# A value path by tokens-stationary products and SBUF transfers, and two of four query maskings on ScalarE, in a fused convolution and window-attention kernel

## The chip, the cores and the metric

One core of a Trainium2 chip runs the whole program. The metric is the device time of one execution in microseconds; less is better. The kernel before takes 12109.98 us in the median of three runs (12109.95 to 12117.94).

## The reference

The input is 32 images of 128 x 128 pixels with 64 channels, fp32. Two layers follow one another, each with a residual and a group norm in front:

```python
x = x + conv3x3(quantize(group_norm(x)), binary_weights) + b                  # layer 0
x = x + proj(concat(local_mixer(xn[..., :32]), global_mixer(xn[..., 32:])))   # layer 1, xn = group_norm(x)
# local_mixer, in windows of 8 x 8 = 64 tokens, 4 heads of 8 channels:
#   q, k, v = xn @ w_qkv.T + b ;  softmax(q k^T / sqrt(8) + pos_emb) @ v
# global_mixer: rfft2, amplitude and phase scaled per channel, irfft2, abs
```

The change lies in the local mixer: in how v gets to the place where the last product reads it, and in how q is masked per head.

## The kernel before, in words

The images go through one hardware loop as a software pipeline: a pass of the loop does layer 1 of image i and layer 0 of image i+1. There are 31 such passes, a first section with layer 0 alone and a last one with layer 1 alone. Each engine has its own instruction stream, written out by hand by the function `program` of its block; engines meet only in counting semaphores, `signal(name, per image)`.

An image has 256 windows, worked in 16 units of 8 pairs of windows (16 windows, 1024 tokens). A unit u goes through these steps, named as in the code:

- `project` (L616, L617): TensorE multiplies the normalised image by the weights of q and k, and by those of v. The 512 columns are tokens, the 128 output rows are channels of two windows.
- `queries_values` (L887, L889) and `keys` (L897) on ScalarE: q, the bf16 head of v and k leave PSUM. `value_rest` (L1233) on VectorE makes the bf16 rest of v; it frees the PSUM slot.
- `queries` (L1242) on VectorE: four copies of q, each multiplied by a 0/1 column that keeps one head, into `qm`. q times k then gives all heads at once.
- `values` (L641): eight bf16 transposes on TensorE turn v to tokens by channels; ScalarE's eight copies (L912) put it into `vt`.
- `scores` (L630): a bf16 product of queries and keys, whose row maxima VectorE takes (L1224); `maxima` (L650) transposes them, ScalarE negates them (L919).
- `weights` (L692, L696) for the two halves of the unit: the fp32 scores again, with the maximum subtracted by a product, exponential on ScalarE (L967), rounding rest on GpSimd (L1395).
- `weigh` (L664): weights times `vt`, with the row sums in two more columns; `normalise` (L1249, L1254) on VectorE; `attended` (L673) transposes back and ScalarE copies to `cat` (L929).

TensorE's order within unit u is: weights(u,0), weigh(u-1,1), pixels of the next image (L519, in units 0 to 2), project(u+2), maxima(u+1), weights(u,1), a convolution block of the next image (L532, in units 9 to 14), attended(u-1), weigh(u,0), scores(u+2), values(u+2). After unit 8 stand the inverse transform of the first half of the channels and the forward transform of the second; after unit 15 the inverse of the second half, the output projection (L768, L683), and the next image's projection of unit 0 with its first forward transform, into which units 0 and 1 are woven. VectorE, ScalarE and GpSimd also carry the spectrum (amplitude and phase, `spectrum(half, step)`) and the norms and quantisation of layer 0, spread over the units.

PSUM is two rings: three slots of 1024 words (`large`) and two of 512 (`small`). A function, `plan_section`, lists all uses in TensorE's order; each use takes the next slot of its ring, and waits for whoever empties the use that had the slot before (`emptied`). `pv`, `ot`, `mt`, `vt` and `stat` share the small ring; the others are in the large one.

SP's queue loads pixels: two transfers of 256 KB per eighth of an image, each waiting for the transposes that free its buffer. ScalarE issues the output transfers.

## Time and profile before

| | |
|---|---|
| median of three timed runs | 12109.98 us |
| span of the profiled execution (its own device time is not given) | 12127.2 us |
| TensorE, VectorE, ScalarE, GpSimd busy | 83%, 69%, 60%, 26% |
| mean granted TensorE clock | 0.942 |
| one pass of the loop (image) | 376.5 us |
| chain that ended last: issue, TensorE, VectorE, ScalarE, GpSimd | 34%, 30%, 16%, 10%, 8% |
| a convolution block of 18 matmuls on TensorE | 3.9 us |
| DMA | 287.8 MB, 24 GB/s |

The table is read from the top: the median is what a change is measured against; the profile comes from one other execution, whose span is 0.14% longer. The busy shares say which engines are full on average, the clock how long TensorE ran at its lower level. The chain gives, for the time that set the end, on which engine it was spent; "issue" is time in which an engine waited for nothing that the profile shows.

### The profile page before, as it was taken

What the parts mean: (1) busy time and instruction counts of PE and PEld (TensorE: products, weight loads), DVE (VectorE), ACT (ScalarE), POOL (GpSimd) and SP (SyncE); (2) the same over time, 40 slices, a digit from 0 to 9 for tenths busy, and PEclk for the clock granted to TensorE, in tenths of its full rate; (3) what the DMA queues carried; (4) which work ended last, traced back from release to release, by engine and by line L of the source; (5) the groups of instructions that cost most, each with busy time, mean ns of one, the idle gap of its engine ahead of it and who ended that gap; (6) DMA issues with size and microseconds to landing.
All of it is one profiled execution on the core that took longest, in us unless ns stands there. A gap on an engine that the chain in (4) does not pass through costs nothing.

```text
span 12127.2 us, 234845 instructions
## 1 busy us (share of the span) xinstructions
PE 10076.8 (83%) x93442; PEld 7659.3 (63%) x93442; DVE 8382.0 (69%) x12233; ACT 7232.8 (60%) x12225; POOL 3142.1 (26%) x1549
## 2 busy tenths in 40 slices
PE   5888888888888888888888888888888888888887
PEld 4666666666666666666666666666666666666666
DVE  5677676676766767767667677676776766767666
ACT  4556665566655666555665556665566655666555
POOL 1222222232222322222222222232222222322223
PEclk9999999999999999999999999999999999999999
DMA  1100111001110011100111100111001110011100
GB/s 37 29 15 15 29 29 29 18 13 29 29 29 21 9 29 29 29 25 5 29 29 29 29 8 22 29 29 29 15 15 29 29 29 16 15 29 29 29 15 15
DMA packets 614470, 287.81 MB, mean 24 GB/s; under 512 B 544656, under 2 KB 547728, under 8 KB 613264
## 3 DMA queue, kind: packets, MB, share of 16 engines
q1 hardware_dynamic: 539536, 136.91, 5.6%
q10 hardware_dynamic: 73728, 134.25, 2.9%
q8 instruction: 827, 13.55, 0.5%
q14 instruction: 379, 3.10, 0.1%
HBM read 136.87 MB, written 134.22 MB: 22 GB/s over the span
## 4 chain that ended last, share of the span: by engine, by line
issue 34%; PE 30%; DVE 16%; ACT 10%; POOL 8%; ACTq 1%; SPq 0%; DVEq 0%; DMA 0%; POOLq 0%
PE large L692 7%; POOL pr L1395 5%; DVE qm L1242 5%; PE large L768 4%; ACT vt L912 3%; PE large L532 3%; DVE bn L1123 2%; PE large L630 2%; PE large L683 2%; PE large L696 2%; ACT pr L967 1%; PE large L553 1%; DVE g L1283 1%; DVE mx L1224 1%; PE large L543 1%
## 5 line engine op out<-in xcount | busy, mean ns | idle before, releaser
L1395 POOL TENSOR_TENSOR pr<-pr 128x1024 bf16<-128x1024 f32 x1024 | 2019.9, 1973 | 6724.1 <-ACT pr L967 6711.3
L692 PE MATMUL large<-qm,ks 128*128 128x256 f32 x8192 | 2733.8, 435 | 87.1 <-issue 87.1
L1242 DVE TENSOR_SCALAR qm<-qs,head 64x512 f32<-64x512 f32 x2048 | 1477.2, 779 | 998.2 <-PE large L696 736.7
L967 ACT ACTIVATE pr<-large 128x1024 f32<-128x1024 f32 x1024 | 1050.4, 1026 | 1503.2 <-PE large L696 1489.7
L692 PEld LDWEIGHTS large<-qm,ks 128*128 128x128 f32 x8192 | 1361.3, 209 | 140.0 <-issue 118.1
L1224 DVE TENSOR_REDUCE mx<-large 128x16 f32<-128x1024 f32 x1024 | 1206.5, 1220 | 311.7 <-PE large L630 297.8
L630 PE MATMUL large<-ks,qm 128*128 128x128 bf16 x8192 | 680.4, 241 | 886.6 <-issue 454.8
L912 ACT ACTIVATE vt<-small 64x128 bf16<-64x128 bf16 x4096 | 1117.1, 273 | 292.1 <-PE small L664 202.7
L696 PEld LDWEIGHTS large<-mt,pick 128*128 128x128 bf16 x8192 | 843.6, 103 | 682.0 <-issue 114.5
L696 PE MATMUL large<-mt,pick 128*128 128x128 bf16 x8192 | 1176.7, 227 | 0.0
L630 PEld LDWEIGHTS large<-ks,qm 128*128 128x128 bf16 x8192 | 571.3, 108 | 941.0 <-issue 845.0
L897 ACT ACTIVATE ks<-large,b_k 32x512 f32<-32x512 f32 x1024 | 699.4, 683 | 655.4 <-PE large L696 647.3
L532 PE MATMUL large<-qp,conv_w 128*128 128x512 bf16 x4608 | 1043.5, 380 | 14.7 <-DVE qp L1145 14.7
L664 PE MATMUL small<-vt,pr 128*128 128x34 bf16 x32768 | 982.5, 177 | 39.5 <-DVE y L1254 36.1
L664 PEld LDWEIGHTS small<-vt,pr 128*128 128x128 bf16 x32768 | 953.1, 97 | 64.8 <-DVE y L1254 46.8
L929 ACT ACTIVATE cat<-small,b_v 64x256 f32<-64x256 f32 x1024 | 482.7, 471 | 538.8 <-PE small L673 525.1
L532 PEld LDWEIGHTS large<-qp,conv_w 128*128 128x128 bf16 x4608 | 439.3, 97 | 511.8 <-issue 18.6
L1152 DVE SCALAR_TENSOR_TENSOR xt<-large,conv_step,xt 128x1024 f32<-128x1024 f32 x256 | 327.6, 1280 | 570.5 <-PE large L532 569.5
L1219 DVE TENSOR_SCALAR planes<-planes 128x1040 int32<-128x1040 int32 x320 | 230.3, 737 | 690.5 <-ACT planes L840 643.1
L1123 DVE BATCH_NORM_STATS2 bn<-xt 128x6 f32<-128x512 f32 x1024 | 642.0, 681 | 24.9 <-ACT xt L804 16.0
L1254 DVE TENSOR_TENSOR y<-small,rz 64x128 f32<-64x128 f32 x2048 | 589.3, 288 | 49.4
L768 PE MATMUL large<-cat,w_p 128*128 128x512 f32 x1024 | 531.2, 651 | 70.6 <-DVE cat L1267 70.6
(137 smaller groups left out, 18938.9 us busy)
## 6 DMA issues: line engine op xcount, KB each, us to landing
gfo<-x SPq DMA_DIRECT2D x512, 256.0 KB, 3.9
out<-planes ACTq DMA_DIRECT2D x512, 256.0 KB, 2.2
qm<-pos_t SPq DMA_DIRECT2D x16, 64.0 KB
ks<-c_eye SPq DMA_DIRECT2D x16, 32.0 KB
xt<-L_conv_W SPq DMA_DIRECT2D x2, 144.0 KB
dft_h<-c_dft_h SPq DMA_DIRECT2D x1, 128.0 KB
inv_h<-c_inv_h SPq DMA_DIRECT2D x1, 128.0 KB
w_p<-proj_t SPq DMA_DIRECT2D x8, 2.0 KB
```

What stands on the lines that cost most here:

```text
L532: last = nc.tensor.matmul(p[:, k * 512:(k + 1) * 512], conv_w[:, t, :], qp[:, w0:w0 + 4, t // 3:t // 3 + H], start=t == 0, stop=t == 8)
L630: last = nc.tensor.matmul(p[:, (2 * a + hp) * 128:(2 * a + hp + 1) * 128], q_hi, k_hi, start=True, stop=True)
L664: last = nc.tensor.matmul(o, words[:, part::2], vt[:, u % 2, vpart, 4 * s + a, hp, :], start=(part, vpart) == (1, 0), stop=(part, vpart) = ...
L692: nc.tensor.matmul(o, ks[:, u % 2, 4 * s + a, :], qm[:, u % 2, 4 * s + a, :], start=True, stop=False)
L696: last = nc.tensor.matmul(o[:, hp * 128:(hp + 1) * 128], pick[:, m * TOK:(m + 2) * TOK], mt[:, u % 2, :], start=False, stop=hp == 1)
L768: last = nc.tensor.matmul(p[:, k * 512:(k + 1) * 512], w_p[:, :], cat[:, w0:w0 + 4, :], start=True, stop=True)
L912: last = act(o[s * 64:(s + 1) * 64, :, b, :, s * 16:(s + 1) * 16], p[b * 64:(b + 1) * 64, part, :, s, :].rearrange("p t (k c) -> p t k c", ...
L967: act(pr[:, s, :, :], slots.get("st", 2 * u + s)[:, :].rearrange("p (a n) -> p a n", a=4), ACT.Exp)\
L1123: last = v.bn_stats(bn[:, 2 * j + k, :], chunk(xt, j)[:, k * 512:(k + 1) * 512])
L1224: v.tensor_reduce(mx[:, u % 2, s * 16:(s + 1) * 16], slots.get("sm", 2 * u + s, nxt)[:, :].rearrange("p (n j) -> p n j", j=TOK), AX.X, ALU ...
L1242: last = v.tensor_scalar(qm[0:64, u % 2, :, h * TOK:(h + 1) * TOK], q, head[:, h:h + 1], None, ALU.mult)
L1395: eng.tensor_tensor(w.bitcast(bf16)[:, 0::2], w, w.bitcast(bf16)[:, 1::2], ALU.subtract)\
```

## The change

v is no longer computed as channels by tokens and then transposed. ScalarE first copies the unit's pixels into token order (`window`, fp32, into `win_units`, or `win_first` for units 0 and 1). Four matmuls then hold 128 tokens each as the stationary operand and stream the 64 columns of the v weights past them, so v comes out as tokens by channels. Its two bf16 parts are written to `vs` (256 columns in place of 512), and four transfers per unit on SP's queue (`place_v`) bring them into `vt`, 64 bytes at a time. The transposes, the eight copies, and the use `vt` of the small ring are gone. `vt` has the ones columns at its two ends, which moves the columns in `weigh` and `normalise`. SP's program now follows the units, so that the transfers stand in its queue between the pixel loads.

Of the four head maskings of q, VectorE does two and ScalarE two (`queries` on ScalarE, after the second exponential of the unit). `scores` waits for both.

```diff
-SMALL = ("pv", "ot", "mt", "vt", "stat")
+SMALL = ("pv", "ot", "mt", "stat")
+VW = 2 + CA
+PVS = PVW + 1
...
-        vs = sb("vs", [128, 2, PAIRS * TOK], bf16)
+        vs = sb("vs", [128, 2, 2, 4 * 2 * CA], bf16)
...
+            def place_v(u, img):
+                r = u % 2
+                eng.wait_ge(dve_v.sem, dve_v.now(img, u + 1))
+                if u >= 2:
+                    eng.sem_inc(sp_gate, 1)
+                    eng.wait_ge(pe_pv.sem, pe_pv.now(img, 2 * u - 2))
+                for b in range(2):
+                    for s in range(2):
+                        eng.dma_start(vt[s * 64:(s + 1) * 64, r, :, :, s, 1:1 + CA]
+                                      .rearrange("p a (t b) c -> p a t b c", b=2)[:, :, :, b, :],
+                                      vs[b * 64:(b + 1) * 64, r, :, :]
+                                      .rearrange("p a (t s c) -> p a t s c", t=4, s=2)[:, :, :, s, :])\
+                           .then_inc(v_in[r].sem, 16)
+            def program(i, layer1, layer0, slots):
+                n = i + 1
+                if layer0:
+                    pixels(0, n)
+                    pixels(1, n)
+                if layer1:
+                    for u in range(UNITS):
+                        if u >= 1 and u + 1 < UNITS and u != MIDDLE + 1:
+                            place_v(u + 1, i)
+                        if layer0:
+                            for j in (*INPUT_AT[u], *INPUT_LATE_AT[u]):
+                                if j + 2 < 8:
+                                    pixels(j + 2, n)
+                        if u == MIDDLE:
+                            place_v(u + 2, i)
...
+                if layer0:
+                    for u in range(2):
+                        place_v(u, n)
...
 # TensorE, project
-                    nc.tensor.matmul(p[:, 512:1024], w_v[:, :], cols, start=True, stop=True).then_inc(pe_qkv.sem, 1)
+                    win = win_first[u] if nxt else win_units
+                    eng.wait_ge(act_win.sem, act_win.now(img, u + 1))
+                    for t in range(4):
+                        last = nc.tensor.matmul(p[:, 512 + 64 * t:512 + 64 * (t + 1)], win[:, 128 * t:128 * t + 128],
+                                                w_v[:, :], start=True, stop=True)
+                    last.then_inc(pe_qkv.sem, 1)
 # TensorE, scores
                     eng.wait_ge(dve_qm.sem, dve_qm.now(img, u + 1))
+                    eng.wait_ge(act_qm.sem, act_qm.now(img, u + 1))
 # TensorE, weigh
-                    eng.wait_ge(act_vt.sem, act_vt.now(i, u + 1))
+                    for wait in placed((v_in[u % 2],), i, u):
+                        eng.wait_ge(*wait)
...
 # ScalarE
+                def window(u, img, nxt):
+                    if u >= 1:
+                        eng.wait_ge(pe_qkv.sem, pe_qkv.now(img, u - nxt))
+                    cols = g2[:, WIN * (u // 2):WIN * (u // 2 + 1), 64 * (u % 2):64 * (u % 2) + 64]
+                    win = win_first[u] if nxt else win_units
+                    act(win.rearrange("p (n w k) -> p w n k", n=PAIRS, w=WIN),
+                        cols.rearrange("p w (n k) -> p w n k", n=PAIRS), ACT.Copy).then_inc(act_win.sem, 1)
...
-                    act(tokens(vs[:, 0, :].rearrange("p (n t) -> p n t", n=PAIRS)),
-                        windows(p[:, 512:1024]), ACT.Copy).then_inc(act_qv.sem, 1)
+                    if u >= 2:
+                        for wait in placed((v_in[u % 2],), img, u - 2):
+                            eng.wait_ge(*wait)
+                    act(vs[:, u % 2, 0, :], p[:, 512:768], ACT.Copy).then_inc(act_qv.sem, 1)
...
+                def queries(u, img):
+                    if u >= 2:
+                        eng.wait_ge(pe_st.sem, pe_st.now(img, 2 * u - 2))
+                    eng.wait_ge(act_qv.sem, act_qv.now(img, u + 1))
+                    q = qs[:, :].rearrange("p (n t) -> p n t", n=PAIRS)
+                    for h in range(2, HEADS):
+                        last = act(qm[0:64, u % 2, :, h * TOK:(h + 1) * TOK], q, ACT.Copy, scale=head[:, h:h + 1])
+                    last.then_inc(act_qm.sem, 1)
...
 # ScalarE, the order in a unit
                         if u in (0, MIDDLE + 1):
+                            window(u + 2, i, 0)
                             spectrum(u // 8, 0)
                         exponentials(u, 0)
-                        if u not in (0, MIDDLE + 1) and u + 1 < UNITS:
-                            values(u + 1, i, 0)
...
                         exponentials(u, 1)
+                        if u + 2 < UNITS:
+                            queries(u + 2, i)
...
+                        if u + 3 < UNITS and u != MIDDLE:
+                            window(u + 3, i, 0)
...
 # ScalarE, the end of a pass
+                    window(0, n, 1)
+                    window(1, n, 1)
                     queries_values(0, n, 1)
                     keys(0, n, 1)
+                    queries(0, n)
                     forward(0, n, 1)
...
 # VectorE
-                    v.tensor_tensor(o, x, v1, ALU.subtract).then_inc(dve_v.sem, 1)
+                    v.tensor_tensor(vs[:, u % 2, 1, :], slots.get("qkv", u, nxt)[:, 512:768], vs[:, u % 2, 0, :],
+                                    ALU.subtract).then_inc(dve_v.sem, 1)
...
-                    for h in range(HEADS):
+                    for h in range(2):
```

## Rows read from the trace of the kernel before

**Rows 1.** The page's first part: busy us, share of the span, instructions of each engine.
```profile
PE 10076.8 (83%) x93442; PEld 7659.3 (63%) x93442; DVE 8382.0 (69%) x12233; ACT 7232.8 (60%) x12225; POOL 3142.1 (26%) x1549
```

**Rows 2.** The waits view, whole run: engine, line, releaser: us, times, longest us.
```profile
PE large L630 <- issue: 454.8, 113, 7.5
...
PE small L650 <- ACT vt L912: 376.7, 354, 4.2
PE large L630 <- DVE vs L1233: 344.3, 153, 6.8
...
PE small L673 <- ACT vt L912: 77.4, 32, 2.4
...
PE small L641 <- ACT cat L929: 52.0, 165, 0.4
```

**Rows 3.** Windows: units 4, 5 and 9, then one image; us, busy by engine, clock, DMA.
```profile
3993.13:4012.67 19.54, 13.15 (x133) 10.17 (x132) 19.10 (x24) 9.03 (x18) 7.99 (x4) 0.76 0.01 1
4012.67:4025.23 12.56, 10.80 (x132) 7.92 (x130) 11.72 (x18) 9.75 (x20) 3.33 (x2) 1.00 0.01 2
...
4122.64:4137.61 14.97, 12.80 (x113) 8.37 (x112) 10.65 (x11) 10.96 (x14) 6.37 (x3) 1.00 0.00 1
...
3931.18:4307.72 376.54, 314.53 (x2921) 239.60 (x2921) 263.68 (x383) 225.93 (x382) 98.61 (x48) 0.94 0.09 24
```

**Rows 4.** Timeline of unit 5: start us, us, engine, line, tiles, count, idle before.
```profile
4016.87 1.02 PE L617 MATMUL large<-g,w_v 128*128 128x512 f32 x2
...
4018.63 0.28 PE L650 MATMUL small<-ident,mx 128*32 128x128 f32 x1 [0.74 <-ACT vt L912]
4018.75 0.60 PE L692 MATMUL large<-qm,ks 128*128 128x256 f32 x2
...
4021.29 1.38 ACT L897 ACTIVATE ks<-large,b_k 32x512 f32<-32x512 f32 x2 [1.45 <-PE large L696]
4021.39 1.67 DVE L1242 TENSOR_SCALAR qm<-qs,head 64x512 f32<-64x512 f32 x4 [0.49 <-PE large L696]
...
4022.70 1.03 ACT L967 ACTIVATE pr<-large 128x1024 f32<-128x1024 f32 x1
...
4023.15 1.31 PE L630 MATMUL large<-ks,qm 128*128 128x128 bf16 x16 [0.66 <-ACT ks L897]
```

**Rows 5.** Timeline of unit 4: all four masks, then their first two, and GpSimd.
```profile
4003.05 6.66 DVE L1242 TENSOR_SCALAR qm<-qs,head 64x512 f32<-64x512 f32 x4
...
4003.05 2.54 DVE L1242 TENSOR_SCALAR qm<-qs,head 64x512 f32<-64x512 f32 x2
...
4003.18 2.14 POOL L1420 TENSOR_TENSOR planes<-planes,mix 128x1040 f32<-128x1040 f32 x1 [3.19 <-DVE planes L1195]
```

**Rows 6.** Lines by form, whole run: busy us, mean ns, idle before.
```profile
L641 PE MATMUL small<-ident,vs 128*128 128x128 bf16 x4096 | 383.1, 245 | 52.0 <-ACT cat L929 52.0
L1233 DVE TENSOR_TENSOR vs<-large,vs 128x512 bf16<-128x512 f32 x512 | 352.3, 688 | 12.0
L887 ACT ACTIVATE qs<-large,b_q 64x512 f32<-64x512 f32 x512 | 348.9, 681 | 40.1 <-PE large L617 31.1
...
L889 ACT ACTIVATE vs<-large 128x512 bf16<-128x512 f32 x512 | 296.9, 580 | 0.0
...
L860 ACT ACTIVATE gfo<-large 128x1024 f32<-128x1024 f32 x128 | 233.8, 1915 | 35.8 <-PE large L595 35.8
```

**Rows 7.** Timeline, TensorE, inverse transform by rows: 32 passes of 128 columns.
```profile
4240.52 3.82 PE L595 MATMUL large<-inv_w,y 128*128 128x128 f32 x32
```

**Rows 8.** Timeline, end of a pass: ScalarE's first copy of the transform, TensorE's next product.
```profile
4286.79 1.03 ACT L831 ACTIVATE y<-large 128x1024 f32<-128x1024 f32 x1
...
4288.11 0.39 PE L564 MATMUL large<-dft_w_re,y 128*128 128x130 f32 x2
```

**Rows 9.** The page's DMA parts: queue of SP (packets, MB, share), its pixel loads.
```profile
q1 hardware_dynamic: 539536, 136.91, 5.6%
...
gfo<-x SPq DMA_DIRECT2D x512, 256.0 KB, 3.9
```

More of the change, by code:

```diff
@@ L141, in build @@
         dve_qm = signal("dve_qm", UNITS)
-        pe_vt = signal("pe_vt", UNITS)
-        act_vt = signal("act_vt", UNITS)
+        act_qm = signal("act_qm", UNITS)
+        act_win = signal("act_win", UNITS)
+        v_in = [signal(f"v_in{r}", 4 * 16 * PAIRS) for r in range(2)]
         pe_sm = signal("pe_sm", 2 * UNITS)
@@ L237, in build @@
         pr = sb("pr", [128, 2, 4, HEADS * TOK])
+        win_units = y[:, 0, PAIRS * 2 * CA:PAIRS * 2 * CA + PAIRS * TOK]
+        win_first = [pr[:, r, 0:2, :].rearrange("p a n -> p (a n)") for r in range(2)]
         rz = sb("rz", [128, 2, PAIRS, 2])
@@ L247, in build, with placed @@
         small = [ctx.enter_context(nc.psum_tensor(f"small{n}", [128, 512], f32)) for n in range(2)]
+        def placed(sems, img, u):
+            return [(s.sem, s.now(img, s.per // PAIRS * (u // 2 + 1))) for s in sems]
         def plan_section(layer1, layer0):
@@ L473, in _ @@
             assert n[0] == 16 * LOADS, n[0] // 16
-            def image(n):
-                for j in range(8):
-                    if j >= 2:
-                        eng.wait_ge(pe_t1.sem, pe_t1.now(n, j - 1))
-                    else:
-                        eng.wait_ge(pe_f1.sem, pe_f1.before(n, 4))
-                    for s in range(2):
-                        w0 = s * HALF + 8 * j
-                        dst = piece[:, j % 2, :].rearrange("p (w s c) -> p w s c", w=8, s=2)[:, :, s, :]
-                        eng.dma_start(dst, d["x"][n, :, w0:w0 + 8, :]).then_inc(x_in[j % 2].sem, 16)
@@ L487, in _, with pixels @@
-            image(0)
-            with eng.Fori(0, B - 1) as i:
-                image(i + 1)
+            def pixels(j, n):
+                if j >= 2:
+                    eng.wait_ge(pe_t1.sem, pe_t1.now(n, j - 1))
+                else:
+                    eng.wait_ge(pe_f1.sem, pe_f1.before(n, 4))
+                for s in range(2):
+                    w0 = s * HALF + 8 * j
+                    dst = piece[:, j % 2, :].rearrange("p (w s c) -> p w s c", w=8, s=2)[:, :, s, :]
+                    eng.dma_start(dst, d["x"][n, :, w0:w0 + 8, :]).then_inc(x_in[j % 2].sem, 16)
@@ new lines, in program @@
+            def program(i, layer1, layer0, slots):
[13 more added lines that the diff above has]
+                            place_v(u + 2, i)
+                else:
+                    for j in range(2, 8):
+                        pixels(j, n)
+                if layer0:
+                    for u in range(2):
+                        place_v(u, n)
@@ L492, in _ @@
+            run(eng, program)
         @block.tensor
@@ L632, in scores @@
                         last.then_inc(pe_sm.sem, 1)
-                def values(u, img, nxt):
-                    eng.wait_ge(*slots.emptied(i, "vt", u, nxt))
-                    p = slots.get("vt", u, nxt)[:, :].bitcast(bf16)
-                    eng.wait_ge(dve_v.sem, dve_v.now(img, u + 1))
-                    for part in range(2):
-                        for t in range(4):
-                            last = nc.tensor.transpose(p[:, (4 * part + t) * 128:(4 * part + t + 1) * 128],
-                                                       vs[:, part, t * 128:(t + 1) * 128], ident_b)
-                    last.then_inc(pe_vt.sem, 1)
                 def maxima(u, img, nxt):
@@ L663, in weigh @@
                                 for vpart in range(2):
[L664 removed]
+                                    last = nc.tensor.matmul(o, words[:, part::2],
+                                                            vt[:, u % 2, vpart, 4 * s + a, :, 17 * hp:17 * hp + 17],
                                                             start=(part, vpart) == (1, 0), stop=(part, vpart) == (0, 1))
```

56 lines of the change are left out of this document (15 added, 41 removed).

## The prediction

> **What bounds the kernel now.** I read the page's first part, then the waits of the whole run, then one pass of the loop (one image) cut into its 16 units with the windows view, then the timelines of a plain and of a bad unit. TensorE is busy 83% [rows 1], so it is the engine to follow, and its idle 2050 us are what can be won. The waits view says who ends them: the largest are the product of scores (L630) and the transpose of the maxima (L650) [rows 2]. The windows show one image as 376.5 us with 314.5 us of TensorE, and the units as unlike: unit 5 takes 12.6 us at clock 1.00, unit 4 takes 19.5 us at 0.76 with almost the same TensorE work [rows 3]. So the lower level of TensorE's clock (1.2 GHz against 2.4) comes after long idles and makes them dearer, while unit 9, idle for 2.2 us in all (14.97 less 12.80), stays at 1.00 [rows 3].
>
> The plain unit [rows 4]: the maxima's transpose waits 0.74 us for the eight copies of ScalarE into vt, which hold its slot of the small ring. After the weights of half 1 (end T, 0.25 us before ScalarE starts the keys at 4021.29), VectorE does four masks in 1.67 us and the rest of v in 0.69, and the scores start at 4023.15, 0.66 us late. The bad unit [rows 5]: the same four masks take 6.66 us. The first runs, then GpSimd has an instruction of 2.14 us, and one mask gets through between each two of GpSimd's; two masks take 2.54 us. Scores wait 5.7 us there.
>
> That is a lock, not sharing: the mask's 2.54 us for two is 0.4 us plus one whole GpSimd instruction [rows 5]. The Trainium skill (SBUF — State Buffer, section "SBUF: two separate sides") says that GpSimd and a VectorE instruction that reads through both ports take the shared port pair in turns, each for its whole instruction, and that ScalarE has ports of its own. The trace agrees, and by that rule the two masks on ScalarE keep their length under GpSimd.
>
> **The change part by part, per image.** All sums go against this execution's span of 12127.2 us. No device time of the profiled execution itself is given; the median of the timed runs is 17.2 us (0.14%) below the span, and I take that off at the end.
>
> (a) vt leaves the small ring: the waits of L650 and L673 on the copies go: 376.7 + 77.4 = 454 us in the run, 14.2 per image [rows 2]. What is late next for the maxima is the row maximum, which the weights and the product ahead of it cover.
>
> (b) The eight transposes of v: L641 is busy 383 us, 12.0 per image [rows 6]; less the overlap of 0.16 us per group (L650 runs 0.28 us and the next matmul starts 0.12 after it [rows 4]) that is 9.4. Their own wait on the slot, 52.0 us in the run [rows 2], is 1.6 per image more.
>
> (c) The v half of the projection: two passes of 512 columns, 0.86 us in all (1.02 less 0.16) [rows 4], become four times two passes of 64 columns, each with its own load of 128 fp32 columns. Below: 0.43 for a pass of 512, an eighth of it for 64, so 8 x 0.054 = 0.43. Above: passes of 128 columns with their own load, 3.82/32 = 0.119 [rows 7], 8 x 0.119 = 0.95. The load sets it more than the columns; I take 0.70: -0.16 x 16 = -2.5 (bounds -6.9 and +1.4).
>
> (d) The overlap: about 19 waits per image end, and each wait that goes gives the 0.16 us back: -3.0.
>
> (e) The scores' wait, the crux. Before it is 880 us in four lines of the waits view, of which the two largest are shown [rows 2]: 27.5 per image. After, ScalarE does two masks behind the keys and the exponential. In unit 5's times: keys from 4021.29, the exponential ends at 4023.73 [rows 4], then two masks. A mask on ScalarE isn't in the trace; nearest are L887 (64x512, a column as operand) 0.68 and L889 0.58 [rows 6]. I take 0.68 (same shape and kind of operand), so 1.36, and 0.1 to hand over: scores at 4025.2, 3.9 us after the keys start. TensorE is ready 1.2 us after it (4023.15 less 0.66), so it waits 2.7 us where it waited 0.66. This is a new wait. Behind the waiting matmul on TensorE stand the weights of the next unit, and for them all else.
> Units 2, 3, 5, 8: 2.7 each, 10.8. Units 0 and 1 have eight more transposes as cover: 1.9 each, 3.8. Unit 4: VectorE saves 6.66 - 2.54 = 4.1 and 0.3 of the rest of v, but TensorE arrives about 2.9 sooner ((a), (b), (c) and less of the lower clock): 5.7 - 4.4 + 2.9 = 4.2. Unit 7 likewise 3.2. Unit 6 (ScalarE late with sizes and table loads) 3.9 in two places. In units 9 to 14 the 18 matmuls of a convolution stand between and cover ScalarE's masks; VectorE is still late behind the spectrum in three of them, by the same reckoning as in unit 4: 1.3 (9), 3.4 (10), 3.3 (12). Sum 34: +6.5 against 27.5.
>
> Rest of v: L1233 halves, 0.69 to 0.42 [rows 6], counted above. The eight copies on ScalarE go and one fp32 window copy of 128x512 comes, 0.58 as L889, or 0.96 as half of the strided L860 [rows 6]; it stands behind the attention output, a unit ahead of the projection that waits for it, beside TensorE's weights, and costs nothing except in unit 9, where ScalarE leads the chain (inside its 1.3), and at the pass's end. The other added waits (the copy of v on the transfer of two units before, the weighing on its own) come after (i).
>
> (f) The end of a pass: ScalarE's copy of the first transform (4286.79) just made it for TensorE's next product at 4288.11 [rows 8]. Ahead of it now come two windows (1.15), two masks (1.36), the projection 0.4 later, less 0.3 of the halved copy: +2.6; the second unit there gets 0.6 back from the copies. +2.0.
>
> (g) With the transposes gone, weights of the next unit wait for the convolution's eviction in units 9, 10, 12: 0.4 each, +1.2.
>
> (h) The clock: fewer long idles in 6 and 9 to 13, new ones of 2.7 us in 2, 5 and 8, which is between unit 9's 2.2 and the long ones. I take -1 (bounds -5 and +9).
>
> (i) Transfers: 4 per unit, 2048 pieces of 64 bytes, 128 on each of 16 DMA engines. Nearest: SP's pixels, 539536 packets for 5.6% of 16 engines, 20 ns each; or all of the 3.9 us to landing over their 64 packets per engine, 61 ns [rows 9]. So 2.6 to 7.8 us plus some 2.6 to land. They start when the weighing of unit u-1 ends (T - 3.9 of unit u) and are needed at T + 0.4 of unit u+1, some 16 us later. Hidden. On SP they stand ahead of the pixels 5 to 7 only in unit 1, whose scores now wait 1.9 us anyway, and ahead of pixels 0 and 1 at the pass's end, needed 6 us later. Nothing; what it costs if the cover goes is rival 3.
>
> Sum: -14.2 - 9.4 - 1.6 - 2.5 - 3.0 + 6.5 + 2.0 + 1.2 - 1 = -22.0 us per image, x 32 = -704. 12127 - 704 = 11423, less 17: 11406. I say 11400.
>
> A rule that speaks against the second part: the Trainium skill (ScalarE: Activation LUTs, "Rules for kernel authors") wants multiplications on VectorE, which is the faster per element. The trace agrees where GpSimd is quiet (0.42 against 0.68), and disagrees where it isn't (2.14 for one mask). By the rule alone the four masks had better stay where they are, and the +6.5 of (e) would not be there.
>
> **The rivals.**
> 1, less won through the clock or the port: each new idle of units 0 to 8 (seven that have none now) is followed by the lower clock, which costs half of a 2.4 us block, 1.2: +8.4, -13.6 per image, 11675. Or the second mask on VectorE still meets one more GpSimd instruction in units 3, 4, 7, 10, 12: 5 x 2.1 = +10.5, 11740. For: 2.7 us is above the idle that unit 9 bore. Against: GpSimd's next instruction comes 2.3 us on, and two masks are through by then [rows 5].
> 2, more won: the masks on ScalarE cost their pitch of 0.5 or the exponential goes ahead sooner, and the spectrum units give back more: -28, 11215.
> 3, slower: the pieces are what bounds. From 0.11 us each (16 us of slack less 2.6, over 128) the weighing of unit u waits for its transfer. At 0.15 us a unit takes 19.2 us of transfers: 16 x 19.2 = 307 against the some 255 of 376.5 us that the units fill now: about +50 per image, 13700; it is slower than before from about 0.13 (266). Against: 61 ns is all that the rows allow for 256 bytes; but no row has 64 bytes from one partition to another, at an odd place.
> 4, the change doesn't do what it says: the maxima still wait, now for another slot of the ring of two. The slot two back is then the weighing's, released by VectorE before its row maximum, which the maxima need anyhow. (a) would be lost: -8, 11860.
>
> **How the numbers follow.** Forecast (11250 to 11560) 0.50, rival 1 0.23, rival 2 0.14, rival 3 0.08, rival 4 0.05. Range 11080 to 11830: it takes in rivals 1 and 2 and most of the bounds of (c) and (h). What this kernel's measurement can tell is about 0.2%. Faster 0.88, same 0.03, slower 0.09.
>
> **What would show it.** In the waits view L650 on vt and L641 are gone; L630 waits longer in sum, and mostly for ScalarE's mask, 2 to 3 us a time, in units 0 to 8; VectorE's two masks take 0.9 us alone and about 2.5 with GpSimd; unit 4 goes from 19.5 to some 15 us, unit 12 loses some 5 us, unit 5 stays near 12. The weighing waits for no DMA. Wrong would be: the weighing (L664) waiting for vt's transfers, a clock mean under 0.92, masks on ScalarE over 0.9 us, or the eight short passes over 1 us.

## The result, and the profile after

The changed kernel takes 11698.26 us (median of 4 runs, 11697.13 to 11702.29) against 12113.96 us for the kernel before in the same session (4 runs). The ratio is 0.9656, interval 0.9642 to 0.967: 416 us less, 13.0 us per image, where 22.0 per image were forecast. It lies inside the range (11080 to 11830) and outside the forecast's own interval (11250 to 11560), at the place of rival 1 (less won through the clock, 11675). The direction and most of the steps hold; the size does not.

The page of the profile after, first part and chain:

```profile
span 11700.5 us, 233139 instructions
...
PE 9951.4 (85%) x92418; PEld 7890.9 (67%) x92418; DVE 7831.4 (67%) x11209; ACT 6977.5 (60%) x9665; POOL 3146.6 (27%) x1551
...
issue 38%; PE 27%; POOL 13%; DVE 12%; ACT 9%; ACTq 1%; SPq 0%; POOLq 0%; DMA 0%; DVEq 0%
```

TensorE is busy only 125 us less than before (9951.4 against 10076.8, [rows 1]), though the transposes that went were 383 us by themselves [rows 6] and the short passes that came are no dearer than the long ones they replace (below). So other TensorE work has become longer. That is the first thing to see, and the page shows it before any timeline does.

The waits view of the changed kernel (engine, line, releaser: us in total, times, longest us); L672 is the scores, L656 the v half of the projection, L602 the second transform, L696 the weighing, L557 the pixels' transposes:

```profile
PE large L672 <- ACT qm L949: 567.1, 239, 3.1
PE large L672 <- DVE vs L1270: 248.6, 127, 3.8
PE large L672 <- DVE qm L1280: 146.8, 49, 4.3
...
PE large L557 <- DMA gfo<-x: 70.1, 66, 3.1
...
PE large L602 <- ACT y L862: 68.0, 49, 1.4
PE large L656 <- ACT pr L915: 64.3, 32, 2.2
...
PE small L696 <- POOL pr L1436: 30.5, 31, 1.2
```

The two waits on vt (454 us, [rows 2]) and the transposes are gone. What is left is one large wait, the scores', 963 us in its three lines: 30.1 per image, where 34 was forecast, and mostly for ScalarE's masks. No line has the weighing waiting for a transfer.

Windows of the changed kernel, columns as in [rows 3]: units 4, 5 and 9 and one image.

```profile
3852.67:3867.86 15.19, 12.35 (x130) 10.03 (x131) 14.61 (x22) 9.97 (x15) 6.54 (x4) 0.84 0.09 10
3867.86:3882.05 14.19, 11.36 (x129) 9.38 (x129) 13.42 (x26) 9.83 (x16) 5.03 (x3) 0.86 0.10 11
3973.36:3987.60 14.24, 12.49 (x111) 8.48 (x110) 9.41 (x9) 12.55 (x18) 6.90 (x3) 1.00 0.00 1
3789.14:4152.68 363.54, 310.95 (x2888) 246.97 (x2889) 247.10 (x350) 217.87 (x303) 98.05 (x48) 0.93 0.15 30
```

Unit 4 goes from 19.54 to 15.19 us, as forecast (some 15). VectorE's two masks take 2.54 us there under GpSimd, where four took 6.66 [rows 5], and the scores' wait falls from 5.66 to 2.84 us; most of the rest is the transposes and the wait on vt:

```profile
3862.90 2.54 DVE L1280 TENSOR_SCALAR qm<-qs,head 64x512 f32<-64x512 f32 x2
```

Unit 5, which was to stay near 12, goes from 12.56 to 14.19 in these two passes (from 13.57 to 14.41 in the median of all passes), and its clock from 1.00 to 0.86: units 2 and 5 pay for the others. The timelines of TensorE and of ScalarE in unit 5's second half show how (start us, us, engine, line, tiles, count, idle before):

```profile
3871.91 1.10 PE L652 MATMUL large<-g,w_qk 128*128 128x512 f32 x2
3872.86 1.00 PE L656 MATMUL large<-w_v,y 128*128 128x64 f32 x8
3873.69 0.27 PE L681 MATMUL small<-ident,mx 128*32 128x128 f32 x1
...
3876.59 0.96 PE L696 MATMUL small<-vt,pr 128*128 128x34 bf16 x32
3880.38 1.86 PE L672 MATMUL large<-ks,qm 128*128 128x128 bf16 x16 [2.83 <-ACT qm L949]
3882.05 1.16 PE L725 MATMUL large<-qm,ks 128*128 128x256 f32 x2
```
```profile
3876.35 1.38 ACT L937 ACTIVATE ks<-large,b_k 32x512 f32<-32x512 f32 x2 [1.35 <-PE large L729]
3877.75 1.02 ACT L1002 ACTIVATE pr<-large 128x1024 f32<-128x1024 f32 x1
3878.79 1.33 ACT L949 ACTIVATE qm<-qs,head 64x512 f32<-64x512 f32 x2
```

ScalarE can start the keys only when the second weights (L729) let go of their buffer; then come 1.38 us of keys, 1.02 of exponential, 1.33 of masks, 3.8 us in a row. TensorE has 1.2 us of work left when the keys start (3877.55 less 3876.35) and waits 2.83 (2.7 was forecast). And then the part that was not forecast: the 16 matmuls of the scores take 1.86 us instead of 1.08 and the first matmuls of the weights 1.16 for two instead of 0.65; TensorE runs at the lower of its two levels after the idle. The windows view of the 1.3 us before the idle and of the scores behind it gives the granted clock (the number after GpSimd's) as 1.00 and 0.50:

```profile
3876.20:3877.50 1.30, 1.30 (x38) 1.23 (x36) 1.30 (x3) 1.14 (x2) 0.00 (x0) 1.00 0.00 0
3880.40:3882.00 1.60, 1.60 (x16) 1.60 (x17) 1.47 (x6) 1.55 (x4) 0.34 (x1) 0.50 0.00 0
```

### The profile page after: what moved, and what is told of

It reads as the page before. It is cut to its first block, busy times and chain, and to the rows that moved or that the text cites. A ratio compares the mean times of both kernels' runs of the same rounds, so it can differ in the third digit from the quotient of the medians.

```text
span 11700.5 us, 233139 instructions
## 1 busy us (share of the span) xinstructions
PE 9951.4 (85%) x92418; PEld 7890.9 (67%) x92418; DVE 7831.4 (67%) x11209; ACT 6977.5 (60%) x9665; POOL 3146.6 (27%) x1551
## 3 DMA queue, kind: packets, MB, share of 16 engines
q1 hardware_dynamic: 1620880, 204.15, 11.4%
## 4 chain that ended last, share of the span: by engine, by line
issue 38%; PE 27%; POOL 13%; DVE 12%; ACT 9%; ACTq 1%; SPq 0%; POOLq 0%; DMA 0%; DVEq 0%
POOL pr L1436 7%; PE large L725 6%; PE large L799 4%; DVE qm L1280 2%; PE large L716 2%; PE large L672 2%; PE large L656 2%; PE large L652 1%; DVE g L1323 1%; PE large L729 1%; ACT ks L937 1%; ACT qm L949 1%; PE large L581 1%; PE large L591 1%; PE small L696 1%
## 5 line engine op out<-in xcount | busy, mean ns | idle before, releaser
L725 PE MATMUL large<-qm,ks 128*128 128x256 f32 x8192 | 2887.8, 454 | 105.9 <-issue 98.9
L672 PE MATMUL large<-ks,qm 128*128 128x128 bf16 x8192 | 738.7, 259 | 963.0 <-ACT qm L949 567.1
L725 PEld LDWEIGHTS large<-qm,ks 128*128 128x128 f32 x8192 | 1437.4, 220 | 124.2 <-issue 123.8
L1280 DVE TENSOR_SCALAR qm<-qs,head 64x512 f32<-64x512 f32 x1024 | 928.5, 945 | 763.7 <-PE large L729 475.2
L729 PEld LDWEIGHTS large<-mt,pick 128*128 128x128 bf16 x8192 | 870.0, 106 | 733.6 <-issue 175.5
L672 PEld LDWEIGHTS large<-ks,qm 128*128 128x128 bf16 x8192 | 639.6, 116 | 996.2 <-issue 994.7
L729 PE MATMUL large<-mt,pick 128*128 128x128 bf16 x8192 | 1211.3, 233 | 0.0
L696 PE MATMUL small<-vt,pr 128*128 128x34 bf16 x32768 | 981.1, 178 | 31.7 <-POOL pr L1436 30.5
L696 PEld LDWEIGHTS small<-vt,pr 128*128 128x128 bf16 x32768 | 950.9, 97 | 53.1 <-issue 39.0
L949 ACT ACTIVATE qm<-qs,head 64x512 f32<-64x512 f32 x1024 | 683.4, 714 | 12.9
L925 ACT ACTIVATE qs<-large,b_q 64x512 f32<-64x512 f32 x512 | 348.9, 681 | 549.6 <-PE large L656 548.2
```

The lines of the kernel that those rows point to most:

```text
L672: last = nc.tensor.matmul(p[:, (2 * a + hp) * 128:(2 * a + hp + 1) * 128], q_hi, k_hi, start=True, stop=True)
L696: last = nc.tensor.matmul(o, words[:, part::2], vt[:, u % 2, vpart, 4 * s + a, :, 17 * hp:17 * hp + 17], start=(part, vpart) == (1, 0), st ...
L725: nc.tensor.matmul(o, ks[:, u % 2, 4 * s + a, :], qm[:, u % 2, 4 * s + a, :], start=True, stop=False)
L729: last = nc.tensor.matmul(o[:, hp * 128:(hp + 1) * 128], pick[:, m * TOK:(m + 2) * TOK], mt[:, u % 2, :], start=False, stop=hp == 1)
L949: last = act(qm[0:64, u % 2, :, h * TOK:(h + 1) * TOK], q, ACT.Copy, scale=head[:, h:h + 1])
L1280: last = v.tensor_scalar(qm[0:64, u % 2, :, h * TOK:(h + 1) * TOK], q, head[:, h:h + 1], None, ALU.mult)
```

## The experiments

Gains are counted against the kernel before in the same session. The theory: the wait of 2.8 us that the change puts into units 2 to 8 costs twice, once as idle and once as lower clock in the blocks behind it, and this second price is what is missing from the gain. The rivals: VectorE's port, the transfers and the pixels they stand ahead of, and the short v passes with the pass's end.

**All four masks back on VectorE**, the value path new:

```diff
-                    for h in range(2):
+                    for h in range(HEADS):
                         last = v.tensor_scalar(qm[0:64, u % 2, :, h * TOK:(h + 1) * TOK], q, ...
```

> The changed kernel with all four head maskings back on VectorE; the value path stays new. Theory (the new idle ahead of the scores costs twice, once itself and once as TensorE's lower clock behind it): plain units 2, 3, 5, 8 get back to a wait of some 0.5 us and to blocks of 1.1 and 2.6 us, 3.5 to 4 us each, and lose in the units where GpSimd works (4, 6, 7, 9, 10, 12) some 2.5 to 4 us each, as four masks take 6.7 us there: -15 and +15 to +24 per image, so 11650 to 12000 us. Rival 1 (the masks' place has little weight, the missing gain lies in the v passes, the pixels and the pass's end): within 60 us of the changed kernel in both ways, and the units' lengths hardly move. Rival 2 (VectorE's port loses more than the idle costs): units 2, 3, 5, 8 gain at most the 2.2 us of the shorter wait, total 12000 to 12400.

Measured: 11819.91 us, ratio 0.9747 (0.9731 to 0.9764), inside the theory's band. The waits of the scores and VectorE's masks in unit 4 of one pass, with GpSimd's instructions beside them:

```profile
PE large L670 <- issue: 555.8, 119, 8.4
PE large L670 <- DVE vs L1254: 419.2, 138, 7.7
```
```profile
3907.04 6.66 DVE L1264 TENSOR_SCALAR qm<-qs,head 64x512 f32<-64x512 f32 x4
```
```profile
3907.20 2.10 POOL L1445 TENSOR_TENSOR planes<-planes,mix 128x1040 f32<-128x1040 f32 x1 [3.18 <-DVE planes L1218]
3909.46 1.90 POOL L1420 TENSOR_TENSOR pr<-pr 128x1024 bf16<-128x1024 f32 x1 [0.16 <-POOL planes L1445]
3911.31 2.11 POOL L1447 TENSOR_TENSOR planes<-planes,mix 128x1040 f32<-128x1040 f32 x1
```

In this unit the masks still take 6.66 us, as in [rows 5], and the scores wait 6.54; in units 2, 5, 7 and 8 of this pass they wait 0.2 to 1.0 and take 1.08 to 1.09. So the masks' half of the change trades one kind of unit for another, and gives 113 us on top of the new value path (415.7 less 302.4).

**The masks alone**, on the old value path (two on VectorE, two on ScalarE behind the second exponential):

```diff
-                    for h in range(HEADS):
+                    for h in range(2):
                         last = v.tensor_scalar(qm[0:64, u % 2, :, h * TOK:(h + 1) * TOK], q, ...
...
                         exponentials(u, 1)
+                        if u + 2 < UNITS:
+                            queries(u + 2, i)
```

> The kernel before with only the masks changed (two on VectorE, two on ScalarE behind the second exponential); the value path is the old one, with its transposes and its eight copies on ScalarE. Theory: each plain unit gets the 2 us of new wait, partly covered by the eight transposes (1.1 us), and some lower clock; units 4, 7, 10, 12 give back 3 to 4 us each: between -5 and +3 us per image, 11950 to 12210 us. By additivity this and the kernel with all masks on VectorE give the whole 416 us between them. Rival (the new wait costs nothing beyond itself and the masks are the good half of the change): 11700 to 11900.

Measured: 12171.15 us, ratio 1.0045 (1.0028 to 1.0061): slower by 0.45%. The theory's band holds, its additivity doesn't: -302 us for the values alone and +49 for the masks alone make -253, and both make -416. The waits show what goes with it:

```profile
PE large L632 <- ACT qm L927: 742.6, 282, 3.0
PE small L652 <- ACT vt L915: 329.2, 353, 4.4
```

ScalarE still has the eight copies of v, and its masks put 743 us of wait ahead of the scores, which wait 1005 us in all their lines (880 before), while the copies' own wait stays at 329 (377 before, [rows 2]). Of these two versions the masks pay only on the one where the copies have gone. The Trainium skill (ScalarE: Activation LUTs, "Rules for kernel authors") would have kept the multiplications on VectorE. On the old value path the runs agree with it by 49 us; on the new one they disagree by 113.

**Filling the idle**, the test of the clock itself:

```diff
                         p = slots.get("sm", 2 * u + s, nxt)
+                        if s == 0 and not nxt and 4 <= u <= 10:
+                            for t in range(11):
+                                nc.tensor.matmul(p[:, 0:512], conv_w[:, 8, :],
+                                                 conv_w[:, 0:4, :].rearrange("p t c -> p (t c)"), start=True, stop=True)
```

(The waits for keys and masks stand behind these products.)

> The changed kernel with eleven bf16 products of 512 columns on TensorE (constants, into the scores' own slot, overwritten by the scores) in the idle ahead of the scores of units 2 to 8; they feed no result. Theory of the clock: the idle stays as long for the scores, but TensorE works through it, so the scores take 1.1 us in place of 1.9 and the next weights 2.6 in place of 3.1 to 4.5: 1.0 to 1.8 us in seven units, 7 to 12 us per image, 11310 to 11480 us. Rival (the idle itself is the whole loss, the lower clock costs nothing that is on the path): 11680 to 11720. Rival (the filling comes late for its slot or is itself at the lower clock and delays the scores): 11750 to 11950.

Measured: 11344.38 us, ratio 0.936 (0.9344 to 0.9376): 778 us less than before, 362 more than the changed kernel gives, 11.3 per image, for work that computes nothing. Both rivals' bands are left far behind. Unit 5 and one image in the windows view, and the timeline at the end of unit 5 (L667 are the filling products, L677 the scores):

```profile
3745.56:3758.07 12.51, 12.10 (x139) 9.00 (x140) 12.06 (x20) 8.35 (x14) 6.28 (x4) 1.00 0.11 12
3671.35:4023.02 351.67, 310.95 (x2959) 239.86 (x2966) 246.30 (x350) 218.43 (x303) 98.15 (x48) 0.98 0.15 31
```
```profile
3753.47 0.96 PE L701 MATMUL small<-vt,pr 128*128 128x34 bf16 x32
3754.49 2.32 PE L667 MATMUL large<-conv_w 128*128 128x512 bf16 x10
3757.16 1.08 PE L677 MATMUL large<-ks,qm 128*128 128x128 bf16 x16 [0.35 <-ACT qm L954]
3758.07 0.65 PE L730 MATMUL large<-qm,ks 128*128 128x256 f32 x2
```

ScalarE is no faster here; from the weighing's start to the scores' start it is 3.69 us, against 3.79 in the changed kernel. But the scores take 1.08 us, the first two matmuls of the weights 0.65, and the unit 12.51 us at clock 1.00. TensorE's busy time in the image is 310.95 us, the same as in the changed kernel, though it holds some 77 products more. So the idle alone was not the whole price: the rest was the clock. The Trainium skill (TensorE: Matmul & The Clock Gate, "HAM oscillation — how this bites in real kernels") tells of a loop whose every step starts at the lower clock because each follows a wait, and advises ordering the work so that the waits don't come back at each step; units 2 to 8 of the changed kernel (0.84 in unit 4, 0.86 in unit 5) are such a loop, and this run is the cure without the reordering.

**The masks ahead of the exponential**:

```diff
                             keys(u + 2, i, 0)
+                            queries(u + 2, i)
                         exponentials(u, 1)
-                        if u + 2 < UNITS:
-                            queries(u + 2, i)
```

> The changed kernel with ScalarE's two masks straight behind the keys, ahead of the second exponential of the unit. Theory: the scores' wait in units 2 to 8 falls from 2.8 to 1.8 us, 1.0 each, and some of the lower clock behind it goes (0 to 1.3 each): 7 to 16 us per image, 11190 to 11470 us; the exponential comes 1.3 us later, and the weighing of half 1 stands behind 2.6 us of weights, which covers it. Rival (the delayed exponential is late for GpSimd and so for the weighing, which takes the wait over): 11650 to 11750 with a new wait for GpSimd ahead of the weighing of 1 us a unit.

Measured: 11475.67 us, ratio 0.9465 (0.9449 to 0.9481), 231 us more gain than the changed kernel's, 7.2 per image: the lower end of the theory's 7 to 16, and 6 us above its band, whose upper end is 11470.

```profile
PE large L672 <- DVE vs L1269: 265.5, 98, 3.5
PE large L672 <- DVE qm L1279: 251.1, 106, 4.3
PE large L672 <- ACT qm L949: 240.2, 153, 2.0
```

The wait for ScalarE falls from 567 to 240 us (to 1.8 a time in units 2, 5, 7 and 8); some of it passes to VectorE's masks (147 to 251), which are now the later ones in the units with GpSimd. The weighing takes over no wait of note (41.6 us in the run for GpSimd, against 30.5).

**The scores moved behind the next unit's first weights**, so that real work fills the time:

```diff
                         weights(u, 0)
+                        if u >= 1 and u + 1 < UNITS:
+                            scores(u + 1, i, 0)
...
                         weigh(u, 0)
-                        if u + 2 < UNITS:
-                            scores(u + 2, i, 0)
```

> The changed kernel with the scores of unit u+2 moved from the end of unit u to the next unit, behind its first weights, and the transpose of the maxima behind the second weights; ScalarE copies the maxima and does the second exponential ahead of keys and masks; the row maxima on VectorE move along. Nothing is filled in: 4 us of real TensorE work come between the keys and the scores. Theory (the chain weights, keys, exponential, masks, scores is what TensorE waits for, and the lower clock follows it): the wait of 963 us goes almost whole and the clock stays up in units 1 to 8; not all of it is won, since the weights now wait for the maxima in units where GpSimd slows VectorE: 10700 to 11250 us, clock over 0.95. Rival (VectorE's chain of row maxima, masks and normalising sets the unit's length anyway): 11350 to 11700, with a new wait for VectorE of 2 us ahead of the weights.

Measured: 12365.71 us, ratio 1.0215 (1.0191 to 1.0239): slower than before, and neither theory nor rival. Three lines of the waits tell it (L650 is the projection's first matmul, L723 the weights, L670 the scores):

```profile
PE large L650 <- ACT pr L998: 540.2, 229, 7.6
...
PE large L723 <- DVE mx L1257: 302.8, 170, 3.3
...
PE large L670 <- ACT qm L945: 40.5, 111, 0.9
```

The scores' wait did go (567 to 41 us for ScalarE), but the ring of three large slots turned: with the scores in their new place the projection gets the slot that the first half's exponential must empty, and that stands behind ScalarE's masks, copies and table loads. The weights now wait for the row maxima too, 303 us. The order on one engine fixes who shares a slot with whom; I had moved the work and not looked at the ring.

**The transfers**: the pixels' DMAs issued ahead of the placing of v, and the placing with a quarter of its bytes (the weighing then uses old values for the other three quarters of v).

```diff
-                                      .rearrange("p a (t b) c -> p a t b c", b=2)[:, :, :, b, :],
+                                      .rearrange("p a (t b) c -> p a t b c", b=2)[:, :, 0:1, b, :],
```
```diff
-                        if u >= 1 and u + 1 < UNITS and u != MIDDLE + 1:
-                            place_v(u + 1, i)
                         if layer0:
                             ...
                                     pixels(j + 2, n)
+                        if u >= 1 and u + 1 < UNITS and u != MIDDLE + 1:
+                            place_v(u + 1, i)
```

> The changed kernel with the pixels' DMAs of a unit issued ahead of the placing of v on SyncE's queue. Theory (the placing holds up the pixels of units 0 and 1, 1.2 to 1.6 us in unit 1, and the idle lowers the clock): -1 to -2.5 us per image, 11620 to 11670 us, and the wait of the pixels' transposes for DMA falls from 70 to some 17 us. Rival (the transposes wait for VectorE or ScalarE anyway): 11690 to 11710.

> The changed kernel with a quarter of the bytes and pieces in each placing of v (two of the eight pairs; the rest of vt is left as it was, so the weighing uses old values), all waits kept. Theory (the transfers are hidden): 11660 to 11710 us, no more than the pixels' wait goes. Rival (transfers contend with pixels or with the engines' SBUF traffic, or the weighing is late by them): below 11600.

Measured: 11712.61 us, ratio 0.9665 (0.9649 to 0.9681), for the pixels first, and 11705.42 us, 0.9653 (0.9637 to 0.9669), for the quarter. The changed kernel's 0.9656 lies in both intervals. The first misses its theory's band and lies 3 us above the rival's; the second lies in its theory's. The pixels' wait in the first, then in the second:

```profile
PE large L557 <- DMA gfo<-x: 28.9, 34, 3.4
```
```profile
PE large L557 <- DMA gfo<-x: 67.8, 67, 3.0
```

With the pixels first their wait falls from 70 to 29 us and the time doesn't follow: a later wait takes it over (the scores' for ScalarE's masks is 640 us there, against 567), so my theory on this one falls. With a quarter of the pieces nothing changes at all. The transfers' bytes are hidden, as forecast.

**One mask on ScalarE ahead of the exponential, three on VectorE:**

```diff
-                    for h in range(2, HEADS):
+                    for h in range(3, HEADS):
                         last = act(qm[0:64, u % 2, :, h * TOK:(h + 1) * TOK], q, ACT.Copy, scale=head[:, h:h + 1])
```

> The changed kernel with one mask on ScalarE, straight behind the keys, and three on VectorE. By the theory the plain units gain 0.6 us more over two masks there (VectorE's three take 1.3 us and are through before ScalarE's), but the units under GpSimd take one more of its instructions, 2 us each in 4, 6, 7, 9, 10 and 12: +4 to +12 us per image over two masks behind the keys, 11550 to 11860 us. Rival (the shorter chain in plain units is worth more than the lock): 11250 to 11450.

Measured: 11527.23 us, ratio 0.9505 (0.9489 to 0.9521), 50 us less gain than with two, 1.6 per image. The sign is the theory's, the size less than half of its least (4), so that the time lies 23 us below its band; the rival's band is missed too. VectorE's masks take the wait over:

```profile
PE large L672 <- DVE qm L1279: 427.7, 97, 6.3
```

**Both cures, masks first and fewer filling products** (7 in units 2 and 5 to 8, 9 in unit 3, 12 in unit 4):

```diff
+FILL = {2: 7, 3: 9, 4: 12, 5: 7, 6: 7, 7: 7, 8: 7}
...
+                        if s == 0 and not nxt and u - 2 in FILL:
+                            for t in range(FILL[u - 2]):
```

> Both cures at once: ScalarE's masks straight behind the keys, and filler products of 512 columns in the idle that is left ahead of the scores (7 in units 2 and 5 to 8, 9 in unit 3, 12 in unit 4; they feed no result). Theory: the filler kernel's 11344 less the shorter waits of units 2 and 5 to 8 (1.0 each, 5 us per image, 160 us): 11100 to 11230 us. Rival (the gains are one and the same, shorter idles had let the clock up anyway): 11320 to 11400.

Measured: 11310.93 us, ratio 0.9328 (0.9312 to 0.9343). It is 33 us better than the filling alone, not the 160 of the theory, and 9 us below the rival's band. The rival's reason isn't shown either: in units 2 to 8 the scores take 1.08 to 1.10 us in both profiles, and by the lengths of the units (means over the passes) units 2, 5, 7 and 8 do get 0.6 to 1.0 us shorter than with the filling alone, 3.5 per image. But units 0, 3, 6 and 9 to 11 get 3.7 longer, unit 10 alone 1.5 (15.89 to 17.36); why isn't shown. A last kernel took the masks ahead only in units 2 to 8:

```diff
+                            if 2 <= u <= MIDDLE:
+                                queries(u + 2, i)
                         exponentials(u, 1)
+                        if u + 2 < UNITS and not 2 <= u <= MIDDLE:
+                            queries(u + 2, i)
```

> As with both cures (masks behind the keys, filler products ahead of the scores of units 2 to 8, which feed no result), but the masks go ahead of the exponential only in units 2 to 8. Theory: in units 0 and 1 the earlier masks made the second weights' exponential late for the next weights (0.4 us each, and the scores 1.2 to 1.6 us long, as their second half waited); that goes, 1.0 to 1.8 us per image: 11250 to 11290 us. Rival (units 0 and 1 wait for the pixels anyway, units 9 to 12 get longer by as much): 11295 to 11340.

Measured: 11315.57 us, ratio 0.9338 (0.9323 to 0.9354), in its rival's band and no different from the one above: units 0 and 1 are not where it sticks.

**Keys and masks by halves of the unit**, each half as soon as its own weights let go of the buffer:

```diff
-                        eng.wait_ge(pe_st.sem, pe_st.now(img, 2 * u - 2))
+                        eng.wait_ge(pe_st.sem, pe_st.now(img, 2 * u - 3 + half))
```

> The changed kernel with keys, masks and their signals by halves of the unit: the first four pairs as soon as the first weights have let go of the buffers, the last four behind the second weights, ahead of the exponential; the scores wait by halves. Twice the instructions for keys and masks, no filling. Theory (the chain that sets the wait begins when the second weights let go of the keys' buffer, and half of it needn't): the wait ahead of the scores is under 0.5 us in units 2, 5 and 8 in place of 2.8, without a drop of the clock behind it, and 3 to 5 us shorter in all units with GpSimd's lock too: 10900 to 11300 us. Rival (the longer instruction streams of ScalarE and VectorE, or the exponential 0.9 us later, take over): 11400 to 11700, with waits for GpSimd ahead of the weighing.

Measured: 11614.47 us, ratio 0.9583 (0.9567 to 0.9599): 92 us better than the changed kernel and outside the theory's band, in the rival's, though the waits for GpSimd ahead of the weighing that the rival names stay small (44.1 us, against 30.5). VectorE's four half masks in a unit with GpSimd, and GpSimd beside them:

```profile
3841.45 4.44 DVE L1287 TENSOR_SCALAR qm<-qs,head 64x256 f32<-64x256 f32 x4
```
```profile
3841.61 1.97 POOL L1468 TENSOR_TENSOR planes<-planes,mix 128x1040 f32<-128x1040 f32 x1 [3.19 <-DVE planes L1239]
3843.81 1.93 POOL L1443 TENSOR_TENSOR pr<-pr 128x1024 bf16<-128x1024 f32 x1 [0.23 <-ACT pr L1005]
```

Two whole masks take 2.54 us in this unit of the changed kernel, four halves of the same data 4.44: two of the four stand behind an instruction of GpSimd (not each of them, as the next expectation has it), where one of the two did. So what counts here is how many masks come behind one of GpSimd's instructions, not how long a mask is. With VectorE's masks whole again and filling products in units 3, 4 and 6:

```diff
+FILL = {3: 9, 4: 12, 6: 6}
...
+                        if s == 0:
+                            eng.wait_ge(dve_qm.sem, dve_qm.now(img, u + 1))
+                        eng.wait_ge(act_qm.sem, act_qm.now(img, 2 * u + s + 1))
```

> Keys and ScalarE's masks by halves as before, but VectorE's two masks whole again (its four halved ones each met an instruction of GpSimd), and filler products (9, 12, 6; they feed no result) ahead of the scores of units 3, 4 and 6, where VectorE is late. Theory: in the plain units the wait of 1.1 us between the halves of the scores stays and the clock with it; in the units with GpSimd VectorE is 2 to 4 us earlier than with halved masks; 11150 to 11330 us. Rival (ScalarE's 0.5 us more per unit and the later exponential are what counts): 11400 to 11600.

Measured: 11524.25 us, ratio 0.951 (0.9494 to 0.9526), in the rival's band again. The wait of the second transform for ScalarE, at the pass's end, is 155 us here against 68, and the weights wait 26 us for an exponential that now comes late, where they had no such wait; more instructions on ScalarE aren't free either. The rest of the 194 us above the theory's band is not followed up.

## Why the prediction was right, and where it was not

(a), (b): right. The waits on vt and the transposes are gone whole, the maxima now wait for nothing, rival 4 with them.

(c), mis-sized. The eight short passes start at 3872.86 and the next matmul at 3873.69: 0.83 us, 0.104 a pass, against 0.86 for the two long ones. I took 0.70, between the bounds 0.43 and 0.95; the row it should have been nearest to was the upper one (0.119 a pass with its own load). It gives 0.03 a unit, 0.5 per image in place of 2.5.

(d), a little less: TensorE's idle stretches over 0.1 us are 47 in the pass before and 34 in the pass after, 13 fewer and not 19, which is 2.1 us in place of 3.0.

(e), the crux, right in its mechanism and a little too dear: masks of 0.71 us on ScalarE (0.68 taken; 0.70 to 0.73 in the whole run, under GpSimd too), a wait of 2.82 to 2.84 in units 2, 4, 5, 7 and 8 (2.7 for units 2, 5 and 8), 30.1 per image (34). The masks on VectorE are 0.87 for two alone and 2.54 under GpSimd in units 4 and 12, as said. But the second mask does meet another instruction of GpSimd (rival 1's other half) in unit 3, which (e) counts with the plain units, and in unit 11: there GpSimd is at work when the masks start, and each mask stands behind one of its instructions. Unit 3:

```profile
3845.84 4.69 DVE L1280 TENSOR_SCALAR qm<-qs,head 64x512 f32<-64x512 f32 x2
```
```profile
3845.80 2.40 POOL L1458 TENSOR_TENSOR planes<-planes 128x1040 f32<-128x1040 f32 x1 [2.10 <-DVE planes L1222]
3848.24 2.01 POOL L1436 TENSOR_TENSOR pr<-pr 128x1024 bf16<-128x1024 f32 x1
```

It costs little: unit 3's scores wait 3.68 us, 0.85 more than ScalarE's masks make the others wait, and in unit 11 a convolution covers it (0.17). So the reason given against it, that GpSimd's next instruction comes 2.3 us on, held for unit 4 alone.

(f), a little more: at the pass's end the projection waits 64.3/32 = 2.0 for ScalarE's windows, and the second transform 68.0/32 = 2.1 for its copy, where it waited 0.8 (26.3/32); together +3.3 of waits, +2.9 in the length of that stretch in the pass I compared (28.26 to 31.16, from the last two groups of transposes of g, L543 before, to the next weights), against +2.0.

(g), less: in the units after a convolution the weights start 0.1 us late, not 0.4; 0.3 in place of 1.2.

(h), the step that failed. I took -1 us for the clock. Over one pass, the 16 blocks of scores beyond 1.08 us each and the 32 blocks of weights beyond 2.56 each come to 3.93 + 7.23 = 11.16 us before, 6.35 + 12.17 = 18.52 after, and 0.87 + 3.51 = 4.38 with the filling (of these 14.1 us the filling gained 11.3; the largest wait that grows in their place is for VectorE's y, 214 us in the run against 86). Three of the blocks before are 1.31 us long for a short wait between their halves (unit 5's [rows 4] in a unit at clock 1.00 [rows 3]), 0.7 us in all; the clock's own rise is larger by that. So the term was +7.4 in this pass; as the mean of the whole run it is +6.4 (11.4 to 17.8). That is 7.4 to 8.4 us off, 240 to 270 us in the run, most of the miss of 288. My reason was that 2.7 us lies between unit 9's harmless 2.2 us and the long idles. But that one idle stands behind 18 convolution matmuls, which units 2 to 8 don't have, and it was no safe sign even there: in the changed kernel unit 10 waits 2.11 us behind its convolution and its scores take 1.87. I had the price (rival 1: half of a 2.4 us block in seven units, +8.4) and gave it 0.23. That rival 1's total, 11675, lies only 23 us from the measured time is partly luck, as (c) and (d) missed one way and (e) the other.

(i): right; the pixels' wait rose from 17 to 70 us in the run, but the two runs on the transfers show that neither it nor the pieces cost time, and rival 3 with its 64-byte pieces has no ground.

The sum by measured terms, per image, against -22.0: +2.0 (c), +0.9 (d), -3.9 (e), +0.9 (f), -0.9 (g), +7.4 (h, by the run's mean) makes -15.6, where -13.0 was measured. The windows of the two passes say where the rest lies. TensorE's idle time fell by 9.4 us (from 376.54 less 314.53 to 363.54 less 310.95), where the waits of (a), (b), (e), (f) and (g) made 6.1; its busy time fell by 3.6, where the work of (b), (c), (d) and (h) made 15.9. So the whole miss, and more, is in TensorE's work and not in its waits. Other blocks at the lower clock, which (h) here doesn't count, are the likely part of what is left, but no run splits them off.

Of what was to show it wrong, "eight short passes over 1 us" and "masks over 0.9" didn't come; the clock's mean, 0.927, stayed just above the 0.92 I had named, from 0.942. As a mark it was too coarse: a fall of 0.015 went with 240 to 270 us.

What stays open: whether an order without filling products reaches 11311 us. The one tried failed by its slot ring, and a third buffer for keys and queries was not tried.

## What to carry to other kernels

A new wait on the engine that bounds the kernel has two prices: its length, and what the blocks behind it cost at the lower clock; look for the second in the blocks' own lengths (1.08 or 1.86 us for the same 16 matmuls) and price it before the chain is moved, for it can be the larger one: here the scores' wait grew by 2.6 us per image (30.1 less 27.5) and the lower clock by 6 to 7. Where such an idle can't be closed, products that feed nothing are a cheap test of how much is clock, and here a cure (11344 and 11311 us against 11698). When work is moved on one engine, walk the ring of shared buffers again: a wait that leaves one matmul may come back under another through the slot it inherits.

## What the hardware showed that I had not expected

The lower clock doesn't follow each idle of the same length. After the 158 idles of 2.78 to 2.88 us in the changed kernel's run the scores took between 1.09 and 1.89 us, and in the kernel with the masks alone, after 209 such idles, 1.08 or 1.09 in 110 cases and 1.86 to 1.89 in 89. So the wait's length alone doesn't tell the price, and these runs don't say what does.

An fp32 pass of 64 columns takes 0.104 us with its own load of 128 columns (rows of L656 above), a quarter of the 0.43 of a pass of 512, and little less than the 0.119 of a pass of 128 columns [rows 7]. So at this length the columns hardly count; that the load sets it fits these rows, but no run changes the load alone.
